# One fp32 product of h in place of three fp16 ones in the first gate of a recurrent scan

## The diff under test

The product of the second chunk of h (k = 1) into the first gate chunk (m = 0) becomes one fp32 matmul of `h_all` with `wT`, the unsplit Wh; the other three pairs keep their three fp16 products. The matmuls of a step are put in another order, so that the first gate chunk is closed before the second one's products with the second chunk of h. For the second chunk, ScalarE makes `h_all` ahead of `h_hi`, and VectorE's subtraction waits for `h_hi`. The two bias matmuls of the next block move from the side work of steps 1 and 2 to that of step 3.

```diff
                 if mid and s == 1:
                     up_base(n + 1, 1, 0, ("hh", "lh", "hl"))
-                    gate_bias(n + 1, 0)
                 if mid and s == 2:
                     up_base(n + 1, 1, 1, ("hh", "lh", "hl"))
+                if mid and s == 3:
+                    gate_bias(n + 1, 0)
                     gate_bias(n + 1, 1)
-                if mid and s == 3:
                     up_adapter(n + 1, 1, (0,))
...
-                for k in range(C):
-                    pe.wait_ge(hi_made, 2 * (t - 1) + k + 1)
-                    for m in range(C):
-                        for w in range(2):
-                            pe.matmul(pre_gate[n % 2][m][:, s * B:(s + 1) * B],
-                                      wh_part[:, w, k, m * P:(m + 1) * P], h_hi[:, k, :],
-                                      start=False, stop=False, skip_group_check=True)
-                for k in range(C):
-                    pe.wait_ge(lo_made, 2 * (t - 1) + k + 1)
-                    for m in range(C):
-                        mm = pe.matmul(pre_gate[n % 2][m][:, s * B:(s + 1) * B],
-                                       wh_part[:, 0, k, m * P:(m + 1) * P], h_lo[:, k, :],
-                                       start=False, stop=(k == C - 1), skip_group_check=True)
-                        if k == C - 1:
-                            mm.then_inc(gate_in, 1)
+                before, last = ((t - 1) // TB) % 2, (t - 1) % TB
+
+                def gate_h(m, weights, h, stop=False):
+                    return pe.matmul(pre_gate[n % 2][m][:, s * B:(s + 1) * B], weights[:, m * P:(m + 1) * P], h,
+                                     start=False, stop=stop, skip_group_check=True)
+
+                pe.wait_ge(hi_made, 2 * (t - 1) + 1)
+                for m in range(C):
+                    for w in range(2):
+                        gate_h(m, wh_part[:, w, 0, :], h_hi[:, 0, :])
+                pe.wait_ge(h_made, 2 * t)
+                gate_h(0, wT[:, 1, :], h_all[:, before, 1, last, :])
+                pe.wait_ge(lo_made, 2 * (t - 1) + 1)
+                gate_h(0, wh_part[:, 0, 0, :], h_lo[:, 0, :], stop=True).then_inc(gate_in, 1)
+                gate_h(1, wh_part[:, 0, 0, :], h_lo[:, 0, :])
+                pe.wait_ge(hi_made, 2 * t)
+                for w in range(2):
+                    gate_h(1, wh_part[:, w, 1, :], h_hi[:, 1, :])
+                pe.wait_ge(lo_made, 2 * t)
+                gate_h(1, wh_part[:, 0, 1, :], h_lo[:, 1, :], stop=True).then_inc(gate_in, 1)
...
                     act.wait_ge(pre_made, 2 * (TB * n + s) + c + 1)
-                    act.activation(h_hi[:, c, :], pre[c][:, :, 1], ACT.Tanh, scale=0.5).then_inc(hi_made, 1)
+                    if c == 0:
+                        act.activation(h_hi[:, c, :], pre[c][:, :, 1], ACT.Tanh, scale=0.5).then_inc(hi_made, 1)
                     act.activation(h_all[:, n % 2, c, s, :], pre[c][:, :, 1], ACT.Tanh, scale=0.5).then_inc(h_made, 1)
+                    if c == 1:
+                        act.activation(h_hi[:, c, :], pre[c][:, :, 1], ACT.Tanh, scale=0.5).then_inc(hi_made, 1)
...
-                    dve.wait_ge(h_made, 2 * t + c + 1)
+                    dve.wait_ge(h_made if c == 0 else hi_made, 2 * t + c + 1)
```

## The computation

```python
x = x + layer0(x, cond)          # MLP 256 -> 256 -> 256 with gelu and rank-8 adapters
def step(h, z_t):                # h: 32 x 256
    gate = sigmoid(h @ Wh.T + z_t @ Wz.T + b)
    h_new = tanh(h * (1 - alpha) + gate * z_t)
    return h_new, h_new
_, hs = scan(step, cond, x over the 256 steps)
x = x + hs
```

## Where the time went without the edit

| what | value |
|---|---|
| median of 3 runs | 446.9 us (446.85 to 447.25) |
| the profiled execution | 447.24 us, span 445.5 us |
| granted TensorE clock in it, mean | 0.957 |
| TensorE matmuls, busy | 414.9 us (93%), 4475 |
| TensorE weight loads, busy | 286.7 us (64%), 4491 |
| VectorE, busy | 363.5 us (82%) |
| ScalarE, busy | 264.4 us (59%) |
| VectorE scan (L731) | 512 times, 287 ns each |
| products with h_hi (L432) | 2040 times, 180 ns each |
| products with h_lo (L438) | 1020 times, 183 ns each |

### One profiled run, no edit

How to read it: one execution, slowest core, us unless ns; L and a number is a source line. 1 busy time by engine, 2 the same in 40 slices (tenths; PEclk the granted TensorE clock), 3 DMA queues, 4 the chain that set the end, 5 groups by cost and what they waited for, 6 DMA issues and landing times.

```text
span 445.5 us, 13381 instructions
## 1 busy us (share of the span) xinstructions
PE 414.9 (93%) x4475; PEld 286.7 (64%) x4491; DVE 363.5 (82%) x1833; ACT 264.4 (59%) x1736; POOL 28.3 (6%) x39
## 2 busy tenths in 40 slices
PE   6999999999999999999999999999999999998643
PEld 3447767666676767666776767667676767676432
DVE  3274888888888888888888888888888888888776
ACT  2023666666766566666666566666766666666443
POOL 2000001010100101010100101010101001010000
PEclk9999999999999999999999999999999999997555
DMA  7960225333243535343243535343232536150301
GB/s 272 422 282 1 97 94 92 102 56 72 75 88 96 96 96 92 100 67 75 70 79 96 96 96 96 97 80 100 47 78 85 93 95 97 49 94 5 49 1 48
DMA packets 11451, 42.64 MB, mean 96 GB/s; under 512 B 1491, under 2 KB 2166, under 8 KB 10358
## 3 DMA queue, kind: packets, MB, share of 16 engines
q0 software_dynamic: 4176, 15.21, 20.9%
q1 hardware_dynamic: 7200, 26.58, 17.4%
q10 hardware_dynamic: 6, 0.00, 0.0%
HBM read 18.19 MB, written 23.59 MB: 94 GB/s over the span
## 4 chain that ended last, share of the span: by engine, by line
PE 80%; DMA 9%; ACT 4%; DVE 3%; issue 2%; SPq 1%; POOL 0%; DVEq 0%; POOLq 0%; ACTq 0%
PE mlp L296 21%; PE pre_gate L432 16%; PE pre_gate L438 13%; PE mlp L330 11%; PE pre_gate L296 11%; PE mlp L271 6%; DMA w<-in_W 4%; DMA out<-z_lo 4%; DVE pre L731 3%; ACT h_hi L599 2%; ACT gl L592 2%; PE pre_gate L346 1%; SPq L190 1%; PE pre_gate L330 0%; DVE z_lo L716 0%
## 5 line engine op out<-in xcount | busy, mean ns | idle before, releaser
L731 DVE TENSOR_TENSOR_SCAN pre<-zp,gl 128x64 f32<-128x64 f32 x512 | 123.6, 287 | 50.7 <-ACT gl L592 50.4
L432 PEld LDWEIGHTS pre_gate<-h_hi,wh_part 128*128 128x128 f16 x2040 | 80.1, 97 | 94.0 <-ACT h_hi L599 89.3
L599 ACT ACTIVATE h_hi<-pre 128x32 f16<-128x32 f32 x512 | 97.3, 198 | 60.7 <-DVE pre L731 60.2
L432 PE MATMUL pre_gate<-h_hi,wh_part 128*128 128x32 f16 x2040 | 106.3, 180 | 20.8 <-ACT h_hi L599 19.6
L592 ACT ACTIVATE gl<-pre_gate 128x32 f32<-128x32 f32 x512 | 74.0, 197 | 85.1 <-PE pre_gate L438 79.4
L722 DVE SCALAR_TENSOR_TENSOR gl<-h_all,leak_col,zp 128x32 f32<-128x32 f32 x510 | 104.1, 246 | 0.0
L600 ACT ACTIVATE h_all<-pre 128x32 f32<-128x32 f32 x512 | 95.7, 191 | 0.0
L438 PE MATMUL pre_gate<-h_lo,wh_part 128*128 128x32 f16 x1020 | 87.0, 183 | 0.6 <-DVE h_lo L740 0.5
L740 DVE TENSOR_TENSOR h_lo<-h_all,h_hi 128x32 f16<-128x32 f32 x510 | 80.3, 185 | 2.5 <-ACT h_all L600 2.5
L296 PE MATMUL mlp<-xT,down 128*128 128x512 f32 x120 | 67.9, 650 | 2.8 <-DMA xT<-in_x 2.8
L438 PEld LDWEIGHTS pre_gate<-h_lo,wh_part 128*128 128x128 f16 x1020 | 58.0, 98 | 7.6 <-DVE h_lo L740 0.9
(11 more groups left out here) (120 smaller groups left out, 408.3 us busy)
## 6 DMA issues: line engine op xcount, KB each, us to landing
xT<-in_x SPq DMA_DIRECT2D x16, 512.0 KB, 4.1
w<-in_W SPq DMA_DIRECT2D x8, 1024.0 KB, 15.8
out<-h_all POOLq DMA_DIRECT2D x15, 512.0 KB, 5.3
out<-z_hi SPq DMA_DIRECT2D x14, 512.0 KB, 4.9
out<-z_lo POOLq DMA_DIRECT2D x14, 512.0 KB, 8.7
wT<-in_Wt SPq DMA_DIRECT2D x1, 512.0 KB, 10.9
out<-yT SPq DMA_DIRECT2D x1, 512.0 KB, 2.6
down<-in_down SPq DMA_DIRECT2D x1, 256.0 KB, 2.8
```

Of the source, the lines that this page charges most:

```text
L432: pe.matmul(pre_gate[n % 2][m][:, s * B:(s + 1) * B], wh_part[:, w, k, m * P:(m + 1) * P], h_hi[:, k, :], start=False, stop=False, skip_gr ...
L599: act.activation(h_hi[:, c, :], pre[c][:, :, 1], ACT.Tanh, scale=0.5).then_inc(hi_made, 1)
L731: dve.tensor_tensor_scan(pre[c].rearrange("p b j -> p (b j)"), zp[:, n % 2, c, s, :, :].rearrange("p b j -> p (b j)"), gl[:, c, :, :].rear ...
```

## On the chip

About level: a run takes 0.43% less time than it did.

The changed kernel took 444.89 us (median; 447.01 before in the same measurement), a ratio of 0.9957 with a 95% interval from 0.9945 to 0.9968: faster by 0.43%, about half of what was forecast, and within the range. The profiled execution's span went from 445.5 to 443.7 us.

The account below looks back on a forecast made before the run. The recurrence was taken to set the time. A net gain of about 0.2 us per block in 14 blocks, 2.8 us in all, plus 1.5 us from the last two, gave 443 us, from 438 to 450.

Parts of the forecast that it names:

- That the first gate waits for h's second low part: Ordinary step: the first gate tanh waits for h's second low part, starting 0.98 us after the step's first activation.
- The gain of an ordinary step: Where TensorE keeps up, the first gate tanh starts near 202.48 instead of 202.53: 0.04 to 0.06 us won per step.
- The two passes of the fp32 product: First gate's product with h's second chunk: two passes of 0.11 to 0.13 us each, from 201.99 to near 202.22.
- Behind `down`: Four steps of sixteen in 14 of 16 blocks, TensorE late: near 0.48 us for 0.35, 0.08 to 0.13 us lost.
- The last two blocks, without down, give 1.5 us more: Last two blocks, which have no products with `down`: 1.5 us won beyond the 2.8 us of the other blocks.
- the 2.8 forecast: The 14 blocks with `down`: a net gain of about 0.2 us per block, 2.8 us in all.
- The rival: Side work fills TensorE between steps everywhere: ordinary steps win nothing, late ones lose 0.13 us each, 454 us; slower 0.30.

## Review

### Why the prediction had the right sign and half the size

**The main cause.** The fp32 product spares the first gate the wait for the low part of h's second chunk, and an ordinary step falls from 1.54 to 1.46 us. Over the first 14 blocks, with the price paid behind `down`, that gained 4.05 us in the profiles. The last two blocks gave 2.70 us of it back: from the tenth step of the last block but one to the end TensorE is granted half its clock, and nearly all steps there take 1.69 to 1.76 us for 1.56. With the change in the first 14 blocks alone the kernel took 442.88 us (ratio 0.9921); with the whole change it took 444.89 us (0.9957), beside 447.01 before.

**That the first gate waits for h's second low part: right.** With the new order but three fp16 products in place of the fp32 one, three fewer products stood ahead of the first gate's end, and the kernel took 446.3 us, ratio 0.9992: no gain. Its gate tanh still came 0.28 us after the low part. So the new order of the products does not carry the gain by itself, and the move of the bias products does not either (444.39 us when they were put back). The order of the activations was not run apart from the fp32 product.

**The gain of an ordinary step, put at 0.04 to 0.06 us: a little too small.** In a step where TensorE keeps up it was 0.08 us (0.90 us for 0.98 from the first activation to the gate tanh). The two passes of the fp32 product had been sized at 0.22 to 0.26 us from fp32 products in the start-up; in the step the next load came 0.19 us after the first of theirs. A weight load in fp32 is recorded with a median of 189 ns, in fp16 with 96, but the two loads of a product overlap and take 0.30 us together. Not all twelve steps of a block that were to win did so alike: nine won about 0.07 to 0.08 us, the first two about 0.05 and 0.03, and one lost 0.03, the step behind the side work's products of x with the adapters. There TensorE comes late as well, which the forecast had not seen: its first load of the step came 0.44 us after the first activation, for 0.25 in an ordinary step. The twelve together come to 0.76 us, against 0.5 to 0.7 forecast.

The Trainium skill, page "TensorE: Matmul & The Clock Gate", section "Weight-path perf modes — Fast Weight Load (FWL) and DoubleRow", says that the fast weight load is not used for fp32 and measures it at about twice the speed. The trace fits that, with 189 ns against 96; no run here shows which loads were fast ones.

**Behind `down`, a loss of 0.08 to 0.13 us in four steps of a block: right.** There TensorE has no time left over, and the products with h took 0.45 us for 0.35. Those steps take 1.64 to 1.65 us for 1.54, a loss of 0.42 us in an undisturbed block; with the 0.76 that the other twelve win, the block goes from 24.72 to 24.38 us, 0.34 us less, where the forecast was 0.2 us less. Without the fp32 product these steps were at 1.54.

**"The last two blocks, without down, give 1.5 us more": this step failed.** It carried a price from full clock into a stretch at half clock. Without `down` TensorE has less to do there, and its clock had already fallen there in the kernel before. These are the clock in the 40 slices of its page, and two stretches of its trace (us, busy us of each engine, granted clock, DMA share, GB/s):

```profile
PEclk9999999999999999999999999999999999997555
```

```profile
300.00:390.00 90.00, 88.88 (x995) 62.05 (x996) 78.71 (x409) 58.66 (x391) 5.20 (x6) 1.00 0.36 82
412.00:438.00 26.00, 13.55 (x201) 10.46 (x202) 20.19 (x103) 12.79 (x102) 0.84 (x1) 0.50 0.17 32
```

From 412 to 438 us TensorE was busy for 13.55 of 26 us and the granted clock was 0.50 (1.2 GHz); from 300 to 390 us it was busy for 88.88 of 90 us at 1.00 (2.4 GHz). At half clock the old step lost little, 1.56 us for 1.54. The new step has two fp32 passes on the path of the first gate, and from its first activation to the gate tanh it took 1.13 us there against 0.90 in a step at full clock; 0.19 us of the difference lies between the first fp32 load and the next product's matmul (0.44 us for 0.25). So instead of a gain of 1.5 us the two blocks lost 2.70, an error of 4.2 us: nine steps still at full clock won 0.67, and the 23 at half clock lost 3.38. The first 14 blocks won 1.25 us more than the 2.8 forecast.

**That it is the clock** was shown by filling TensorE's empty time in these blocks with matmuls whose results nobody reads. The granted clock stayed at 1.00, the steps of the last block went from 1.69 to about 1.47 us, and the kernel took 440.17 us (ratio 0.9854, 0.9831 to 0.9878), although it did more work.

The Trainium skill says on the same page, Part 1, that "the default state is throttled, and activity releases the throttle". The trace agrees: the changed kernel's clock fell between 400 and 402 us, right behind a stretch with little side work (TensorE busy for 1.25 us of the 2 from 398 to 400, after 87.81 of the 88 from 300 to 388), and with the added matmuls it stayed up.

**The rival** said that side work fills TensorE between all steps, so that ordinary steps win nothing and the kernel ends at 454 us. It does not hold: ordinary steps went from 1.54 to 1.46 us.

### What to carry to other kernels

One fp32 product in place of three fp16 ones paid here where the path waited for a part to be made (0.08 us per step), and cost where TensorE itself was the limit (0.10 us per step); price both kinds of step. Read the granted clock of each stretch before a price is carried into it: the stretch with little TensorE work was at half clock here, and an fp32 product that won 0.08 us per step at full clock lost 0.13 there. If a stretch on the path is at half clock, either leave the old form in it (442.88 us here) or give TensorE more to do (440.17 us here).

### What the runs showed of the hardware that was not expected

- Added matmuls whose results nobody reads, in TensorE's empty time, made the kernel faster by about 1.0% against the changed kernel (ratios 0.9854 and 0.9957): the mean granted clock of the execution went from 0.953 to 1.0.
- Half clock costs the two forms of the step very unequally. From the first activation to the gate tanh the old form took 1.00 us at half clock against 0.98 at full, the new one 1.13 against 0.90 (0.90 also in the last block when it was kept at full clock).
- The clock fell and stayed at half although TensorE was never idle for long: in the kernel before, no gap between its matmul records was over 0.9 us from 398 us to 436 us.
